# Edge pass of a graph attention kernel: order of the carried sums against the exponentials and the second key half

## The diff under test

ScalarE issues the scaling of the carried sums after the exponentials of the next tile and after the copy of the second key half, instead of before them. VectorE issues the two adds that use those scaled sums after the second key half and the relation vectors, instead of before them. No instruction is added or removed.

```diff
--- before.py
+++ after.py
@@ -311,11 +311,6 @@
                         act.wait_ge(s_d, a.t - 1)
                     k_half(a, 0)
                 g, c = T(0), T(1)
-                if c.live:
-                    act.wait_ge(s_exp, c.t * 2 + 2)
-                    act.wait_ge(s_agg, c.t + 1)
-                    act.activation(carried[c.slot][:, :], psA[:, CARRIED], ACT.Copy,
-                                   scale=small[c.slot][:, AL]).then_inc(s_cas, 1)
                 if g.live:
                     act.wait_ge(s_m, g.t * 3 + 3)
 
@@ -335,6 +330,11 @@
                     asked(u)
                 if a.live:
                     k_half(a, 1)
+                if c.live:
+                    act.wait_ge(s_exp, c.t * 2 + 2)
+                    act.wait_ge(s_agg, c.t + 1)
+                    act.activation(carried[c.slot][:, :], psA[:, CARRIED], ACT.Copy,
+                                   scale=small[c.slot][:, AL]).then_inc(s_cas, 1)
                 if g.live:
 
                     if g.first >= R:
@@ -385,7 +385,7 @@
                     link(dve.tensor_scalar(spots[:, b, :], row, float(SPOTS + b * W), None, ALU.add))
 
             def step(T):
-                a, g, c = T(-1), T(0), T(1)
+                a, g = T(-1), T(0)
 
                 def k_half(j):
                     dve.wait_ge(s_pk, a.t * 4 + 2 * j + 1)
@@ -421,16 +421,6 @@
                                              op0=ALU.max, op1=ALU.max).then_inc(s_m, 1)
                     dve.wait_ge(s_m, g.t * 3 + 2)
                     dve.tensor_scalar(sm[:, NM], sm[:, MM], -SCALE, None, ALU.mult).then_inc(s_m, 1)
-                if c.live:
-
-                    dve.wait_ge(s_cas, c.t + 1)
-                    if c.first >= U and c.slot % HB == 0:
-                        dve.wait_ge(s_out[c.slot // HB], c.rnd * 16)
-                    dve.tensor_tensor(pairs(acc[c.slot])[:, :, 0:HD],
-                                      psA[:, 0:2 * HD].rearrange("p (o c) -> p o c", o=2),
-                                      pairs(carried[c.slot][:, :])[:, :, 0:HD], ALU.add).then_inc(s_acc, 1)
-                    dve.tensor_scalar(pairs(acc[c.slot])[:, :, HD], pairs(carried[c.slot][:, :])[:, :, HD],
-                                      small[c.slot][:, SUM], None, ALU.add).then_inc(s_acc, 1)
                 if a.live:
                     k_half(1)
                     dve.wait_ge(s_px, a.t + 1)
@@ -445,6 +435,17 @@
                                           high[own, own].bitcast(F32), ALU.subtract).then_inc(s_x, 1)
                     dve.tensor_tensor(small[a.slot][:, MC], psX[:, 0:1], penc[:, bass.ds(a.t, 1)],
                                       ALU.add).then_inc(s_x, 1)
+                c = T(1)
+                if c.live:
+
+                    dve.wait_ge(s_cas, c.t + 1)
+                    if c.first >= U and c.slot % HB == 0:
+                        dve.wait_ge(s_out[c.slot // HB], c.rnd * 16)
+                    dve.tensor_tensor(pairs(acc[c.slot])[:, :, 0:HD],
+                                      psA[:, 0:2 * HD].rearrange("p (o c) -> p o c", o=2),
+                                      pairs(carried[c.slot][:, :])[:, :, 0:HD], ALU.add).then_inc(s_acc, 1)
+                    dve.tensor_scalar(pairs(acc[c.slot])[:, :, HD], pairs(carried[c.slot][:, :])[:, :, HD],
+                                      small[c.slot][:, SUM], None, ALU.add).then_inc(s_acc, 1)
                 if isinstance(g.t, int):
                     tile = g.t if 0 <= g.t < SOON else None
                 else:
```

## What the kernel has to compute

```python
x = x + gnn(layernorm(x), edge_index=(src, dst), edge_type_64)       # 6250 nodes x 256, 200000 edges sorted by dst
x = x + ffn(layernorm(x))                                            # 8 experts, top 2, hidden 1024

def gnn(node_features, ...):                                         # 4 heads of 64
    enh = node_features + 0.1 * query_emb
    Q, K, V = (enh @ Wq + bq), (enh @ Wk + bk), (enh @ Wv + bv)      # each N x 4 x 64
    mod_k = K[src] + 0.2 * rel_w[edge_relations][:, None, :]
    scores = einsum('ehd,ehd->eh', Q[dst], mod_k) / 64 ** 0.5
    seg_max = segment_max(scores, dst)
    ex = exp(scores - seg_max[dst])
    w = ex / segment_sum(ex, dst)[dst]
    agg = segment_sum(w[:, :, None] * V[src], dst)
    msgs = where(deg > 0, agg, V)
    return layernorm(msgs @ Wo + bo + node_features) * gamma + beta
```

## Where the time went without the edit

| what | value |
|---|---|
| time, median of 3 runs | 3118.36 us (3115.27 to 3118.64) |
| span of the profiled execution | 3766.5 us |
| mean granted TensorE clock | 0.872 of full speed |
| busy share PE / DVE / ACT / POOL | 82% / 45% / 39% / 52% |
| DMA | 701.47 MB, mean 186 GB/s |

### Its profile

One profiled execution on the slowest core, in us unless ns is written; L12 is line 12 of the kernel. 1 busy time (PEld: TensorE's weight loads), 2 busy tenths in 40 slices (PEclk: granted clock), 3 DMA queues, 4 the chain that ended last, 5 costly groups with the idle time before them and its releaser, 6 DMA issues. The chain is left out here.

```text
span 3766.5 us, 76572 instructions
## 1 busy us (share of the span) xinstructions
PE 3074.1 (82%) x21228; PEld 2157.6 (57%) x21228; DVE 1702.1 (45%) x6065; ACT 1484.9 (39%) x4653; POOL 1958.4 (52%) x2036
## 2 busy tenths in 40 slices
PE   8687777778778777778778777777777998999998
PEld 6454444444444444444444444444446888889898
DVE  6244444444444444444444444444476654563222
ACT  5343333333333333333333333333335554554332
POOL 6346556555556556555555555555345444432322
PEclk9798888888888888888888888888858999999999
DMA  7556666676666666666666666666475666666764
GB/s 221 167 158 189 192 188 187 186 192 190 186 188 190 191 187 188 188 191 191 185 186 192 190 186 190 189 192 190 129 229 165 207 192 193 191 185 174 199 183 133
DMA packets 292075, 701.47 MB, mean 186 GB/s; under 512 B 44040, under 2 KB 139679, under 8 KB 291796
## 3 DMA queue, kind: packets, MB, share of 16 engines
q0 software_dynamic: 151888, 456.15, 44.2%
q1 hardware_dynamic: 140036, 243.55, 21.4%
HBM read 633.18 MB, written 66.36 MB: 186 GB/s over the span
## 5 line engine op out<-in xcount | busy, mean ns | idle before, releaser
L257 POOL DMA_INDIRECT e_kv<-d_kv,idx x1566 | 1493.8, 954 | 1115.9 <-PE psA L533 660.7
L533 PE MATMUL psA<-e_kv,e_probT 128*32 128x128 f32 x6264 | 518.5, 285 | 297.9 <-issue 292.5
L417 DVE TENSOR_REDUCE e_small<-psD 128x1 f32<-128x384 f32 x261 | 145.4, 557 | 1213.2 <-remote 1209.7
L496 PE MATMUL psK<-consts,e_kv 128*128 128x128 f32 x3132 | 606.7, 327 | 14.7 <-issue 12.6
L317 ACT ACTIVATE e_carried<-psA,e_small 128x130 f32<-128x130 f32 x261 | 96.4, 369 | 1106.5 <-PE psA L533 1101.8
L533 PEld LDWEIGHTS psA<-e_kv,e_probT 128*32 128x32 f32 x6264 | 200.6, 108 | 527.1 <-issue 493.6
L496 PEld LDWEIGHTS psK<-consts,e_kv 128*128 128x128 f32 x3132 | 429.1, 166 | 127.1 <-issue 121.1
L2034 PE MATMUL f_psY<-f_w,f_hT 128*128 x1680 | 397.3, 390 | 44.1 <-ACT f_hT L1626 28.1
L1558 POOL DMA_INDIRECT out<-f_y,f_whose x105 | 166.6, 1587 | 469.1 <-DVE f_y L1892 298.1
L2021 PE MATMUL f_psH<-f_xT,f_w 128*128 128x128 f32 x3360 | 402.4, 279 | 0.0
L1626 ACT ACTIVATE f_hT<-f_psH,f_b 128x128 f32<-128x128 f32 x840 | 236.9, 371 | 413.7 <-PE f_psH L2021 336.5
(11 more groups left out here) (292 smaller groups left out, 4309.4 us busy)
## 6 DMA issues: line engine op xcount, KB each, us to landing
f_w<-in_W SPq DMA_DIRECT2D x113, 1024.0 KB
e_rows<-d_feat SPq DMA_DIRECT2D x174, 288.0 KB
e_kv<-d_kv,idx POOLq DMA_INDIRECT x1566
d_accs<-e_accs SPq DMA_DIRECT2D x87, 195.0 KB
f_xs<-d_xs SPq DMA_DIRECT2D x105, 132.5 KB
d_kv<-p_kv SPq DMA_DIRECT2D x48, 256.0 KB, 2.1
p_x<-in_x SPq DMA_DIRECT2D x49, 128.0 KB, 2.7
n_v<-d_kv SPq DMA_DIRECT2D x49, 128.0 KB
```

Source lines behind the costliest of these rows:

```text
L257: pool.indirect_dma_start(out=kv[g.slot][:, t, :], out_offset=None, in_=kv_dram[:, :], in_offset=bass.IndirectOffsetOnAxis(ap=idx[g.slot][ ...
L496: mm = pe.transpose(psK[:, half, t * P:(t + 1) * P], kv[a.slot][:, third * TS + t, half * P:(half + 1) * P], ident)
L533: mm = pe.matmul(psA[own, 0:2 * HD], probT[c.slot % R][:, j, own], kv[c.slot][:, s * TS + j, D + b * P:D + (b + 1) * P], start=j == 0, sto ...
```

## Forecast, written ahead of the run

The prediction took the loop that TensorE closes with ScalarE and VectorE once per tile as the bound; 0.22 us for 261 tiles, 57 us off 3118, gave 3061 us, range 2985 to 3125.

## On the chip

New time over old: 0.9977, so close to no change.

The changed kernel takes 3109.63 us (median of 15 runs, 3105.23 to 3113.79) against 3116.12 us for the kernel before (15 runs, 3113.37 to 3122.87): a ratio of 0.9977, 95% interval 0.9970 to 0.9984. That is 6.5 us less, clear of the noise, but about a ninth of the 57 us forecast. The loop through TensorE did become shorter; the time did not follow.

A forecast was written before the change was run, and what follows sets the result against it.

The forecast's parts named there:

- what bounds the edge pass: Edge pass: nothing saturated, GpSimd waits 508.6 of 2000 us; the loop TensorE closes with ScalarE and VectorE per tile bounds.
- a loop of 9.8 us: Edge pass: the step length predicted from, of which GpSimd's own issuing takes 7.3 us.
- this case: Edge pass without a profiler's load: GpSimd's 7.3 us may already be the bound, then nothing moves; chance 0.22.
- slower case: Later scaling and adds hold back VectorE's first key copy and TensorE, some 0.1 us per tile, 3144 us; chance 0.20.
- The stall inside a step: TensorE's transposes of the exponentials stand still: 59.3 us in 155 steps, 0.29 us per step over 205; 0.91 in one.
- The size per tile: Edge pass: three quarters of the 0.29 us stall, 0.22 us for 261 tiles, 57 us off.
- Putting the adds last: End of VectorE's step, before a key copy TensorE needs only in the middle of the next; counted as nothing.

## Looking back

### Why the prediction was wrong

**The main cause.** GpSimd bounds the edge pass in both orders. It issues six gathers per tile, one every 1.25 us, 7.5 us per tile, while the loop through TensorE needs 6.4 us per step in the old order and 5.8 us in the new. Taking 0.6 to 0.7 us out of a loop that already waits for data only makes it wait longer: TensorE's wait for gathered keys grew from 95.6 to 161.7 us per 1000 us of the edge pass. With two of the six gathers left out in both orders, the same change is worth 182 us (2870.81 against 2688.79 us); with six gathers it is worth 6.5 us.

**The step that failed: what bounds the edge pass.** The prediction said that nothing there is saturated, because GpSimd waited 508.6 us of 2000 us for the tile sum. That was read from a trace whose span, 3766.5 us, was 21% above the timed 3118.36 us. In a second trace of the same kernel, with a span of 3112.3 us, GpSimd has no such waits behind the first eight steps, only its usual 0.3 us between gathers (38 entries, 11.6 us, in 1000 us). The first trace itself held the warning. Its gathers, by count, durations in ns and first and last start:

```profile
L257 POOL DMA_INDIRECT e_kv<-d_kv,idx x1566: 940/946/1349, 127.3 to 2682.3; - x196
```

The stretch of gathers is 2555 us, and 3766.5 - 2555 = 1211 us lie outside it. If those 1211 us are the same in a timed run of 3118 us, it has 1907 us left for the edge pass, or 7.3 us per tile; if every stage was stretched alike, it has 2115 us, or 8.1 us. GpSimd's issuing alone needs 7.5 us. (The prediction had worked out 7.3 us for it by taking the 508.6 us of waits off the 2000 us; but each of those 205 waits holds the usual gap of 0.3 us as well, and with it that trace too gives 7.6 us.) There was no room left for a loop of 9.8 us. The prediction did name this case, in which GpSimd's issuing may already be the bound and then nothing moves, but it gave no change a chance of 0.22 and put 57 us into its sum. It also ended its range at 3125 us, below the 3144 us of its own slower case.

**The stall inside a step was read rightly.** The prediction held that the exponentials wait behind the carried scaling, that TensorE's transposes of them stand still for that, and that the order takes this away. The second trace of the kernel before shows the stall in every step, 0.67 us at the weight loads, 89.1 us in 1000 us, and with the new order it is 2.5 us. What it got wrong is that this stall sets the time.

**The size per tile was too small, for the same reason.** Three quarters of 0.29 us, 0.22 us per tile, came from the first trace, in which the bias itself was late in 149 of 205 steps. In the second trace the bias is ready well ahead (in the step looked at, at 1001.68 us, where the exponentials start at 1002.56 us), and with two of the six gathers left out, where the loop is the bound, the change is worth 0.70 us per tile.

**Putting the adds last costs the loop nothing that shows**, as the prediction assumed; its slower case, in which they hold back VectorE's key copies, did not come. With two of the six gathers left out a step in the new order takes 5.8 us against 6.5 us, and TensorE's waits that are put down to VectorE's key copies are 10.3 us in 1000 us against 44.4 us in the old order. The scaling and the adds were not moved one without the other, so what each is worth alone is not shown.

**Where the 6.5 us come from.** In the first eight steps TensorE also makes the rest of the queries. A step there takes 10.1 us in the old order and 8.8 us in the new, more than GpSimd's 7.5 us in both, and there GpSimd does wait for the tile sum: 11.1 us beyond its usual gaps in the old order, 1.9 us in the new. With the new order in these steps alone the kernel took 3106.94 us, 9.4 us less than before; with the new order everywhere else it took 3117.86 us against 3116.36 us, and nothing was gained. That the changed kernel keeps only 6.5 of the 9.4 us goes with gathers that take 956 ns in the mean instead of 953 where the loop is in the new order, some 4 us over 1566 gathers. What lengthens them is open, and the intervals of the two ratios to the kernel before (0.9970 to 0.9984 for the whole change, 0.9953 to 0.9979 for the first steps alone) overlap.

Why the first trace was so slow stays open: it showed steps of 9.8 us, and no other run here did. Where it was slow is in its rows. From 600 to 2600 us TensorE's matmuls of the tile sum stood still 239.2 us, 1.2 us per step, for nothing that the profile shows:

```profile
PE psA L533 <- issue: 239.2, 395, 1.2
```

In the second trace, from 600 to 1600 us, they did not stand still at all. The granted clock of the edge pass was 0.85 in the first trace and 0.93 in the second, while a gather took 946 ns in both. So GpSimd's long waits in the first trace go with a slower TensorE, not with slower gathers.

A page of the Trainium skill reads the gathers' rows in the same way: Perfetto Trace Analysis, section "DMA Instruction — SWDGE (GPSIMD)", says that the profiled end of such an instruction is the end of descriptor generation, not of the data's movement. The runs agree: with half the bytes per gather, each took the same 946 ns and the kernel 3113.82 us.

### What to carry to other kernels

Before you trust who waits for whom, hold the trace's span against the timed runs: if it is longer, subtract the stages, and ask whether the fixed pace of some engine (here 1566 gathers, 1.25 us apart, 1958 us of 3116) already fills the time that is left. An engine that looks idle a quarter of the time in a trace 21% too long can be the bound of the timed runs. And a shorter loop behind a fixed supplier shows up as longer waits for data, so the gain is to be had only where the supplier waits for the loop, as in the warm-up here.

What the fixed pace costs is shown by the kernel with two of its six gathers left out: 2688.79 us in the new order, against 3109.63 us with all six. No run here tried to fetch the same rows with fewer gathers.

### What the runs showed of the hardware

The faster loop was granted a lower clock. The rows are of 600 to 1600 us: length, busy us (instructions) of PE, PEld, DVE, ACT and POOL, then the granted clock, the DMA share and GB/s. First the changed kernel, then the same order with four gathers per tile:

```profile
600.00:1600.00 1000.00, 814.69 (x7392) 488.05 (x7392) 570.43 (x2028) 474.13 (x1589) 758.14 (x795) 0.89 0.85 243
```

```profile
600.00:1600.00 1000.00, 957.25 (x9619) 578.94 (x9616) 730.71 (x2631) 612.16 (x2062) 654.38 (x687) 1.00 0.82 225
```

Where TensorE stands still for data the granted clock is 0.89 in the mean (0.92 in the old order, which waits less), and without those waits it is 1.00. Two stretches of the changed kernel, in the same columns, show where it is lost: the first follows on the 4.22 us wait that ends at 1503.27 us, the second on a step without a wait.

```profile
1503.30:1507.00 3.70, 3.70 (x18) 2.08 (x18) 1.31 (x4) 0.48 (x1) 2.79 (x4) 0.54 1.00 335
...
1512.00:1516.00 4.00, 4.00 (x48) 2.32 (x48) 2.35 (x9) 3.04 (x10) 3.09 (x4) 1.00 0.70 196
```

Behind the wait the granted clock is 0.54, near the lower of the two levels (1.2 GHz), and TensorE is busy throughout but slower: the six key transposes that start at 1503.27 us take 1.49 us, and the six that start at 1510.28 us, at a granted clock of 1.00 (2.4 GHz), take 0.82 us. In the other stretch the clock is 1.00 too. So part of a wait is paid again behind it. Here that lies inside GpSimd's 7.5 us per tile and costs nothing that shows.
